# Mamba scan on one core: the state sum by adding transposes, the softplus sum on TensorE, a fourth state's product on GpSimd

## The diff under test

TensorE adds the products H*C into Y by transposing 128x128 blocks with accumulation (eight of them for a state, in place of two identity matmuls over 512 columns), so Y, the gate and its factor zs hold positions on partitions. The gated result is therefore transposed back on TensorE and copied out by ScalarE before the output projection. The softplus sum, until now two GpSimd passes and one VectorE pass, becomes eight identity matmuls into HB, and ScalarE copies dt out. BY_POOL has four states where it had three. The positions of head and tail steps move: the tail's TensorE work now comes after the head's.

```diff
-    STATS_AT, AGGR_AT, GATE_AT, SUM_AT = -9, -8, 3, 12
-    SCALARS_AT, LOST_AT, DTX_AT = -9, 9, 12
-    NORM_AT, HT_AT, SILU_X_AT, SILU_Z_AT, RESIDUAL_AT, DBL_AT, PARTS_AT, EXP_AT, LN_AT, DTX_COPY_AT = -2, 1, 8, 10, 13, 10, 13, 13, 13, 18
-    XT_AT, CONV0_AT, CONV1_AT, Z0_AT, Z1_AT, PROJECT_AT, XPROJ_AT, DTPROJ_AT = -5, -4, -4, -3, -1, 1, 0, 2
-    BY_POOL = (4, 8, 13)
-    PRODUCT_AT = {15: 4, 21: 8, 18: 13}
-    POWERS_AT = {26: 4, 29: 8, 31: 13}
+    STATS_AT, AGGR_AT, GATE_AT = -10, -7, 2
+    SCALARS_AT, DTX_AT = -8, 12
+    NORM_AT, HT_AT, SILU_X_AT, SILU_Z_AT, RESIDUAL_AT, DBL_AT, PARTS_AT, EXP_AT, LN_AT, DTX_COPY_AT, DT_AT = -2, 1, 11, 11, 15, 11, 12, 12, 13, 15, 13
+    XT_AT, CONV0_AT, CONV1_AT, Z0_AT, Z1_AT, PROJECT_AT, XPROJ_AT, DTPROJ_AT, PARTS_SUM_AT, LOG_SUM_AT = -4, -2, -1, 0, 0, 9, 0, 1, 6, 6
+    YT_AT, YT_COPY_AT = 7, 13
+    BY_POOL = (3, 7, 10, 14)
+    PRODUCT_AT = {14: 3, 19: 7, 17: 10, 21: 14}
+    POWERS_AT = {24: 3, 28: 7, 29: 10, 30: 14}
...
-                        if n == 13 and over(u, 1):
-                            store_residual(u - 1)
-                        if n == 15:
-                            own_wait(sp, spare_s, r_stored, 16 * NSEQ + 16 * u)
-                            sp.dma_start(r_tail[:], r_units[u]).then_inc(rt_loaded, 16)
+                        if n == 3 and over(u, 2):
+                            store_residual(u - 2)
+                        if n == 6 and over(u, 1):
+                            load_tail_residual(u - 1)
...
+                def evict_ybT(v):
+
+                    for h in range(EH):
+                        act.wait_ge(ybT_made, EH * v + h + 1)
+                        nc.scalar.copy(ybT[:, h, :], HB[:, h, :]).then_inc(ybT_ready, 1)
...
-                    act.wait_ge(lost_ready, v)
...
-                    act.wait_ge(rel_ready, v)
                     act.wait_ge(w_ready, v + 1)
-                    nc.scalar.activation(u1[:], w1p[:], ACT.Identity, bias=minus_one[:, 0:1]).then_inc(u1_ready, 1)
+                    nc.scalar.activation(u1[:], w1p[:], ACT.Identity, bias=1.0, scale=-1.0).then_inc(u1_ready, 1)
 
                 def softplus_log(v):
-                    act.wait_ge(w_ready, v + 1)
-                    nc.scalar.activation(HB[:], w1p[:], ACT.Ln).then_inc(ln_done, 1)
+                    act.wait_ge(u1_ready, v + 1)
+                    nc.scalar.activation(w1p[:], w1p[:], ACT.Ln).then_inc(ln_done, 1)
+
+                def copy_dt(v, q):
+
+                    act.wait_ge(parts_summed, v + 1)
+                    nc.scalar.activation(dt[:, q], HB[:], ACT.Identity, bias=neg_ln_one[:, 0:1]).then_inc(dt_ready, 1)
...
-                def sum_dt(v, q):
-
-                    own_wait(dve, spare_d, rel_ready, v + 1)
-                    if over(v, 2):
-                        own_wait(dve, spare_d, dA_ready, NN * (v - 1))
-                        if NP:
-                            own_wait(dve, spare_d, powers_ready, EH * NP * (v - 1))
-                    dve.wait_ge(ln_done, v + 1)
-                    v_.scalar_tensor_tensor(dt[:, q], HB[:], neg_ln_one[:, 0:1], rel[:], ALU.add, ALU.add
-                                            ).then_inc(dt_ready, 1)
...
-                def lost_part(v):
-
-                    own_wait(pool, spare_p, u1_ready, v + 1)
-                    g_.tensor_tensor(u1[:], ux[:], u1[:], ALU.subtract).then_inc(lost_ready, 1)
-                    pool.wait_ge(lost_ready, v + 1)
-                    g_.tensor_tensor(rel[:], rel[:], u1[:], ALU.add).then_inc(rel_ready, 1)
...
-                    o = OZ + h * P
-                    mm(HB[:, 1 - h, :], W[:, w, o:o + P], hT[:, DC - 1:], start=True, stop=True).then_inc(z_made, 1)
+                    for t in range(2):
+                        o = DC - 1 + (2 * h + t) * P
+                        ins = mm(HB[:, 1 - h, t * DI:(t + 1) * DI], hT[:, o:o + P], W[:, w, OZ:OZ + DI],
+                                 start=True, stop=True)
+                    ins.then_inc(z_made, 1)
...
+                def sum_parts(v):
+
+                    pe.wait_ge(parts_ready, EH * v + EH)
+                    pe.wait_ge(u1_ready, v + 1)
+                    for h in range(EH):
+                        mm(HB[:, h, :], ident[:], rel[:, h, :], start=True, stop=False)
+                        mm(HB[:, h, :], ident[:], ux[:, h, :], start=False, stop=False)
+                        mm(HB[:, h, :], ident[:], u1[:, h, :], start=False, stop=False)
+
+                def sum_log(v):
+
+                    pe.wait_ge(ln_done, v + 1)
+                    for h in range(EH):
+                        ins = mm(HB[:, h, :], ident[:], w1p[:, h, :], start=False, stop=True)
+                    ins.then_inc(parts_summed, 1)
+
+                def transpose_y(v):
+
+                    pe.wait_ge(yb_ready, v + 1)
+                    for h in range(EH):
+                        for t in range(CT):
+                            ins = nc.tensor.transpose(HB[:, h, t * P:(t + 1) * P], yb[:, t, h * P:(h + 1) * P], ident[:])
+                        ins.then_inc(ybT_made, 1)
...
-                    for h in range(EH):
-                        o = ODG + h * P
-                        mm(Y[:, h, :], late[:, layer, o:o + P], xc[:, par, h, :], start=True, stop=False)
+                    for t in range(CT):
+                        for h in range(EH):
+                            o = ODG + h * P
+                            mm(Y[:, t, h * P:(h + 1) * P], xc[:, par, h, t * P:(t + 1) * P], late[:, layer, o:o + P],
+                               start=(t % 2 == 0 and h == 0), stop=False)
                     for n in range(NST):
                         pe.wait_ge(h_times_c, RC + NST * u + n + 1)
-                        for h in range(EH):
-                            ins = mm(Y[:, h, :], ident[:], H[:, n % RH, h, :], start=False, stop=(n == NST - 1))
+                        for t in range(CT):
+                            for h in range(EH):
+                                ins = mm(Y[:, t, h * P:(h + 1) * P], H[:, n % RH, h, t * P:(t + 1) * P], ident[:],
+                                         is_transpose=True, start=False,
+                                         stop=(n == NST - 1 and t % 2 == 1 and h == EH - 1))
```

More of the change, by code:

```diff
@@ L1059, in emit_attention @@
         xc = sb("xc", [P, 2, EH, L])
-        zs = sb("zs", [P, 2, EH, L])
+        zs = sb("zs", [P, 2, CT, DI])
         dt = sb("dt", [P, 2, EH, L])
@@ L1066, in emit_attention @@
         w1p = sb("w1p", [P, EH, L])
-        minus_one = sb("minus_one", [P, 1])
         one = sb("one", [P, 1])
@@ L1071, in emit_attention @@
         dblT = sb("dblT", [NX, L])
-        yb = sb("yb", [P, EH, L])
+        yb = sb("yb", [P, CT, DI])
+        ybT = sb("ybT", [P, EH, L])
         dA = sb("dA", [P, RA, EH, L])
@@ L1079, in emit_attention @@
             DS = sb("DS", [P, NP, EH, L])
-        Y = top.enter_context(nc.psum_tensor("Y_a", [P, EH, L], F32))
+        Y = top.enter_context(nc.psum_tensor("Y_a", [P, CT, DI], F32))
         HB = top.enter_context(nc.psum_tensor("HB_a", [P, EH, L], F32))
@@ L1110, in emit_attention @@
         ln_one_ready = sem("ln_one_ready")
-        lost_ready = sem("lost_ready")
-        rel_ready = sem("rel_ready")
+        parts_summed = sem("parts_summed")
         dt_ready = sem("dt_ready")
@@ L1123, in emit_attention @@
         yb_ready = sem("yb_ready")
+        ybT_made = sem("ybT_made")
+        ybT_ready = sem("ybT_ready")
         out_ready = sem("out_ready")
@@ L1183, in store_residual, with load_tail_residual @@
                     sp.dma_start(r_units[v + NSEQ], r_tail[:]).then_inc(r_stored, 16)
+                def load_tail_residual(v):
+                    own_wait(sp, spare_s, r_stored, 16 * NSEQ + 16 * v)
+                    sp.dma_start(r_tail[:], r_units[v]).then_inc(rt_loaded, 16)
                 def load_for_pool(v, q):
@@ L1226, in _ @@
                 units(sp.Fori, body)
+                store_residual(NU - 2)
+                load_tail_residual(NU - 1)
                 store_residual(NU - 1)
@@ L1259, in silu_z @@
                             act.wait_ge(yb_ready, v - 1)
-                        nc.scalar.activation(zs[:, q, h, :], HB[:, 1 - h, :], ACT.Silu).then_inc(z_ready, 1)
+                        nc.scalar.activation(zs[:, q, 2 * h:2 * h + 2].rearrange("p t e -> p (t e)"), HB[:, 1 - h, :],
+                                             ACT.Silu).then_inc(z_ready, 1)
+                def evict_ybT(v):
+                    for h in range(EH):
+                        act.wait_ge(ybT_made, EH * v + h + 1)
+                        nc.scalar.copy(ybT[:, h, :], HB[:, h, :]).then_inc(ybT_ready, 1)
                 def evict_residual(v):
@@ L1325, in pieces @@
                             act.preload_act_table_set(EXP_LN)
-                    if p == RESIDUAL_AT and over(v, 2):
-                        evict_residual(v - 2)
-                    if exists(v):
                         if p == DBL_AT:
```

(51 more changed lines are left out.)

## The program it belongs to

```python
xz = jnp.einsum('bld,ed->ble', x, in_w)
xc, z = jnp.split(xz, 2, axis=-1)              # 256 channels each
xc = jax.nn.silu(conv4(xc) + cb)
dbl = jnp.einsum('ble,re->blr', xc, xp_w)
dt, Bm, Cm = jnp.split(dbl, [DT_RANK, DT_RANK + D_STATE], axis=-1)
dt = jax.nn.softplus(jnp.einsum('blr,er->ble', dt, dtp_w) + dtp_b)
dA = jnp.exp(dt[..., None] * A)                # 16 states
dBu = (dt * xc)[..., None] * Bm[:, :, None, :]
h = dA_t * h + dBu_t                           # scan over positions
y = jnp.einsum('ben,bn->be', h, C_t)
y = (y + xc * Dp) * jax.nn.silu(z)
return jnp.einsum('ble,de->bld', y, out_w)
```

## Where the time went without the edit

| what | value |
|---|---|
| time, median of 3 runs | 3083.32 us (3080.67 to 3084.77) |
| the profiled execution | 3078.51 us, span 3076.8 us |
| PE busy over the span | 2275.3 us (74%) |
| DVE busy | 2215.1 us (72%) |
| ACT busy | 1601.6 us (52%) |
| POOL busy | 2410.6 us (78%) |

### One profiled run, no edit

How to read it: one execution, slowest core, us unless ns; L and a number is a source line. 1 busy time by engine, 2 the same in 40 slices (tenths; PEclk the granted TensorE clock), 3 DMA queues, 4 the chain that set the end, 5 groups by cost and what they waited for, 6 DMA issues and landing times. The chain is left out here.

```text
span 3076.8 us, 35727 instructions
## 1 busy us (share of the span) xinstructions
PE 2275.3 (74%) x8112; PEld 1229.5 (40%) x8112; DVE 2215.1 (72%) x3852; ACT 1601.6 (52%) x2391; POOL 2410.6 (78%) x1525
## 2 busy tenths in 40 slices
PE   2218999038889989898998989888888422189990
PEld 2216787013333333333333333333333221167770
DVE  6432121529999999999999999999999676212214
ACT  2213333256777767677776677767776242133330
POOL 3763666329999999999999999999999567746661
PEclk9999999568999999999999999999999755599995
DMA  9714444625655556555555555656555430034446
GB/s 306 220 30 118 114 108 99 188 93 159 182 162 172 171 162 179 164 172 174 161 179 165 176 164 166 179 161 182 162 171 169 120 123 31 21 100 111 104 96 169
DMA packets 402289, 452.53 MB, mean 147 GB/s; under 512 B 47588, under 2 KB 253088, under 8 KB 399968
## 3 DMA queue, kind: packets, MB, share of 16 engines
q1 hardware_dynamic: 361632, 420.75, 47.3%
q0 software_dynamic: 30720, 24.63, 3.0%
q10 hardware_dynamic: 9856, 6.29, 0.7%
HBM read 375.18 MB, written 88.83 MB: 151 GB/s over the span
## 5 line engine op out<-in xcount | busy, mean ns | idle before, releaser
L1513 POOL TENSOR_TENSOR Hst<-Hst,Cb 128x1024 f32<-128x1024 f32 x512 | 1195.6, 2364 | 25.1 <-DVE Hst L1431 22.4
L1613 PE MATMUL Y_a<-Hst,ident 128*128 128x512 f32 x2048 | 989.2, 627 | 56.5 <-POOL Hst L1513 56.1
L1431 DVE TENSOR_TENSOR_SCAN Hst<-dA,DBX 128x512 f32<-128x512 f32 x832 | 963.3, 1197 | 0.0
L1613 PEld LDWEIGHTS Y_a<-Hst,ident 128*128 128x128 f32 x2048 | 396.3, 201 | 605.9 <-issue 465.3
L790 POOL DMA_INDIRECT y_rows<-ye,rows_out x320 | 392.7, 1227 | 259.2 <-DVE ye L764 179.0
L1351 ACT ACTIVATE dA<-dt,lt 128x511 f32<-128x511 f32 x832 | 532.8, 709 | 35.1 <-DVE dt L1392 21.0
L1425 DVE TENSOR_TENSOR DBX<-DTX,Bb 128x512 f32<-128x512 f32 x832 | 526.5, 676 | 5.6 <-ACT DTX L1303 5.5
L735 ACT ACTIVATE hT<-H,b 128x615 f32<-128x615 f32 x256 | 198.0, 774 | 385.3 <-PE H L715 385.3
L572 POOL DMA_INDIRECT xe_slots<-xn,sidx x256 | 257.8, 1007 | 143.2 <-issue 124.4
L700 PE MATMUL Y<-w,hT 128*128 128x128 f32 (+1 forms) x2560 | 318.0, 276 | 2.1 <-DVE ye L764 2.1
L751 DVE COPY xeT<-XT 128x615 f32<-128x615 f32 x64 | 51.1, 799 | 369.3 <-PE XT L687 369.3
(11 more groups left out here) (150 smaller groups left out, 2399.6 us busy)
## 6 DMA issues: line engine op xcount, KB each, us to landing
Cb<-bc_rows SPq DMA_DIRECT2D x512, 256.0 KB, 3.5
Bb<-bc_rows SPq DMA_DIRECT2D x416, 256.0 KB, 3.5
w<-in_w SPq DMA_DIRECT2D x128, 256.0 KB, 3.9
Bs<-bc_rows SPq DMA_DIRECT2D x96, 256.0 KB, 6.1
xe_slots<-empty SPq DMA_DIRECT2D x10, 1983.4 KB, 23.7
xe<-xe_slots SPq DMA_DIRECT2D x64, 258.0 KB
yk<-y_rows SPq DMA_DIRECT2D x32, 512.0 KB, 6.2
y_rows<-zeros SPq DMA_DIRECT2D x8, 1024.0 KB, 12.6
```

The source lines that it names most:

```text
L1431: v_.tensor_tensor_scan(H[:, n % RH, h, :], dA[:, m % RA, h, :], DBX[:, h, :], 0.0, ALU.mult, ALU.add).then_inc(scanned, 1)
L1513: g_.tensor_tensor(H[:, n % RH], H[:, n % RH], Cb[:, s, :].unsqueeze(1).to_broadcast([P, EH, L]), ALU.mult).then_inc(h_times_c, 1)
L1613: ins = mm(Y[:, h, :], ident[:], H[:, n % RH, h, :], start=False, stop=(n == NST - 1))
```

## On the chip

New time over old: 0.9842, so faster.

The changed kernel takes 3034.99 us (median of 4 runs, 3030.11 to 3039.24); before it took 3081.99 us in the same series (4 runs, 3078.01 to 3084.77). The ratio is 0.9842, 95% interval 0.9831 to 0.9854: 47 us less. The profiled execution took 3037.42 us, its span is 3035.7 us.

A forecast was written before the change was run, and what follows sets the result against it. VectorE was taken to bound the Mamba stage; 32 units times 2.6 us saved is 83 us, giving 3,000 us, and 10 to 40 us of ScalarE waits returned made 3,020 us, 8 times in 10 between 2,996 and 3,062.

The forecast's parts named there:

- VectorE sets the pace: Mamba stage: VectorE is busy for all 400 us of the window, ahead of GpSimd at 387.86 and TensorE at 358.88.
- What VectorE sheds: Per unit, VectorE loses the softplus sum (1,252 ns) and one state's two products (675 ns each): 2.6 us, 83 us over 32 units.
- ScalarE takes some of it back: At four points writing powers behind scans, ScalarE's delays make scans wait 0.3 to 1.3 us a unit, 10 to 40 us.
- TensorE does not become the limit: In each unit, cheaper state sums give TensorE back some 11 us, more than its new work takes.
- the argument that the transposes make the room for the softplus sum: On TensorE, transposes cut a state's sum from 1.9 to 1.2 us, outweighing softplus matmuls (7.7 us) and y's transposes (1.2 us).

## Afterwards

### Why the prediction was right, and where its terms were off

The forecast was 3,020 us, between 2,996 and 3,062; the kernel takes 3034.99 us. The main cause of the measured outcome is work taken off VectorE. A unit takes 54.46 us before and 52.50 us after. With only one state's products put back on VectorE a unit took 53.28 us and the kernel 3068.77 us, although GpSimd then had a pass less to do; about 6 us of that loss were longer idle times at the turns of a loop.

That the time stayed inside the range is in part luck. The saving fell some 36 us short of the 83 us that were added up, and only about 12 us of it is of the kind that the forecast named; the turns of a loop and a longer end of the stage, 19 us together, it did not foresee.

- **VectorE sets the pace** was right. It was busy for 400 of 400 us before, and both later changes of its own instructions moved the time: two products put back made the kernel 34 us slower, its loops written out made it 15 us faster. Taking a pass from GpSimd to give those products to VectorE did not help. GpSimd's busy time was forecast to fall to about 50.5 us a unit and came to 50.6 (385.65 of 400 us, at 52.50 us a unit).
- **What VectorE sheds** was sized at 2.6 us a unit, 83 us in all, by adding three recorded durations. It is 54.46 - 52.08 = 2.38 us, 76 us in all: 52.08 us is the unit once VectorE waits for nothing inside it. The run with the fourth state's products put back shows half of it: 53.28 us, with no wait inside the unit, against 52.08. The other half, 54.46 to 53.28 us, goes to the softplus sum by reckoning: no run put it back alone, but VectorE waits for nothing inside a unit in either of these two kernels. Three durations added up gave too much because the records overlap: the softplus sum lasts 1.26 us and the next scan starts 1.18 us after it did; a pair of products, 0.68 us each by the mean, gives way to the scan after 1.18 us. The Trainium skill, Perfetto Trace Analysis, section DVE / Act Engine Instruction, says that a record ends with the acknowledgement of the write, and that the next instruction may begin to fetch its data before that. The trace agrees with 0.08 us of overlap behind the softplus sum.
- **ScalarE takes some of it back** was right in kind and size, but the reason was another. I had expected its spare time to run out at the four points where it writes powers behind a scan. That spare time did not run out: 1.1 us a wait before and after, 136.2 us in 121 waits and 198.8 us in 179, in 1,200 us. The cost came from one place in its order: state 15's dA stood behind state 14's powers and a normalisation of 1.6 us for a later unit, and VectorE's last scan waited 0.32 us for it. With the normalisation moved one step ahead a unit took 52.08 us and the kernel 3023.39 us. At 0.30 to 0.42 us a unit lost (some units wait 0.19 us and take 52.38 us, the others 0.32 us and 52.50 us), this term is some 12 us.
- **What I did not foresee** is some 13.5 us at the turns of a loop. VectorE stood idle 2.4 to 3.0 us ahead of the first product of units 20, 22, 24, 26 and 28, the five jumps back of the second layer's loop over pairs of units; the gates around them lie 54.98 to 55.64 us apart in place of 52.50, 13.5 us more for the five together. With VectorE's units written out and nothing else changed the five idle times were gone and the kernel took 3019.61 us. The loop over the first layer, with the same body, showed none, nor did either loop before the change, so it is not the body alone that decides. The Trainium skill, Runtime: NRT & Kernel Launch, Instruction fetch mechanics, says that a taken branch to a target outside the instructions held on chip waits for them to be fetched. The idle times at the second loop's jumps agree with it. For the first loop's jumps, which cost nothing, the target would have to be held still, and no run shows that: none moved the code in the stream and left all else as it was. So the cause inside the jump stays open.
- **The end of the stage** costs 5.4 us more. Behind the last gate come now, one after the other, transposes of y, two copies by ScalarE, and the output projection: 12.97 us to the next stage, where it was 7.61. With the state sum put back to identity matmuls, which needs neither transposes of y nor copies, it was 8.46 us.
- **TensorE does not become the limit** was right, but the argument that the transposes make the room for the softplus sum was not needed. They gave back 14 us a unit where 11 were forecast (1.92 to 1.05 us a state), and the softplus matmuls took 9.7 us a unit where 7.7 were (212.4 us for 22 units). With the state sum back on identity matmuls and the softplus sum still on TensorE, the kernel took 3034.65 us, the same. TensorE was then busy for 397.25 of 400 us instead of 333.05, at a mean granted clock of 1.00 instead of 0.94. The transposes, which fill the larger part of the diff, bought TensorE idle time that nothing uses.

The sum: 76 us shed, less about 12 for the dA, less 13.5 for the loop turns, is some 50.5 us; the stage from its first product to its last gate is 50.9 us shorter. Less 5.4 us for the longer end, 45 to 46 us. The medians differ by 47 us and the two profiled spans by 41; the 4.4 us between the latter and the sum lie outside the stage, mostly ahead of it, where the profiled executions of the kernels with the changed code differ by up to 6 us among themselves.

### What to carry to other kernels

Where an engine was busy for all of a window, as VectorE here, work taken off it was worth the distance from its start to the next instruction's start (1.18 us), not its recorded duration (1.26 us), and the part of the change that only relieved TensorE was worth nothing, although it took 64 us off its busy time in 400 us. Then list that engine's new idle times one by one: here both had a cause other than an engine being short of time, an order of two steps on ScalarE and a jump back in VectorE's own code. An idle time on the limiting engine that is put down to "issue" and comes back once in a loop's turn is tested by writing that engine's loop out.

### What the runs showed of the hardware that I had not expected

TensorE's busy time is no fixed price. The same softplus matmuls (first group, 88 instructions in 1,200 us) took 62.6 us with transposes around them and 44.9 us among identity matmuls. The granted clock accounts for it, as one unit of the kernel with the transposes shows, first in TensorE's timeline and then in the windows view:

```profile
1496.27 3.71 PE L1643 MATMUL Y_a<-ident,Hst 128*128 128x128 f32 x32
1502.07 1.09 PE L1643 MATMUL Y_a<-ident,Hst 128*128 128x128 f32 x8 [2.09 <-POOL Hst L1511]
1504.40 2.05 PE L1575 MATMUL HB_a<-rel,ident 128*128 128x512 f32 x2 [1.24 <-ACT u L1305]
1506.24 1.72 PE L1576 MATMUL HB_a<-ux,ident 128*128 128x512 f32 x2
1507.79 1.02 PE L1577 MATMUL HB_a<-u,ident 128*128 128x512 f32 x2
```

```profile
1504.00:1506.00 2.00, 1.60 (x2) 0.84 (x3) 2.00 (x4) 1.48 (x3) 1.85 (x2) 0.55 0.75 244
1506.00:1508.00 2.00, 2.00 (x4) 0.86 (x3) 2.00 (x7) 0.90 (x2) 0.84 (x1) 0.59 0.50 161
1508.00:1510.00 2.00, 2.00 (x6) 0.82 (x5) 2.00 (x3) 1.46 (x2) 1.50 (x3) 1.00 0.85 258
```

TensorE had made transposes, stood idle for 2.09 us, made eight more, and stood idle for 1.24 us. The granted clock was then 0.55 and 0.59, most of it at the lower level of 1.2 GHz, and the first pair of matmuls took 2.05 us. From 1,508 us on it was 1.00, the level of 2.4 GHz, and a pair took 1.02 us. With identity matmuls for the state sum the mean granted clock was 0.99 to 1.00 from 1,000 to 2,200 us. What of this the transposes did and what the idle times, no run tried apart. None of it reached the kernel's time: a 64 us fall in TensorE's busy time in 400 us (397.25 to 333.05) was worth nothing.

The same jump back costs VectorE nothing in one loop and 2.4 to 3.0 us in another with the same body; in the kernel with three states on GpSimd all five were 3.76 to 3.89 us. Only the second layer's loop showed it, in every kernel here that has the changed code and the loop.
